# Reordering within a pair: expansion, tanh, attention output and the passes over weights in a fused transformer tower on one core

**Profiler page.** The page is one execution under the profiler, slowest core; times in us unless marked ns, Lnnn a source line. Parts: engine busy times, 40 slices in busy tenths (PEclk is TensorE's granted clock), DMA queues, the critical chain, the costliest instruction groups (busy, mean ns, idle before and its releaser), DMA issues.

```text
span 598.7 us, 9145 instructions
## 1 busy us (share of the span) xinstructions
PE 527.1 (88%) x2919; PEld 314.6 (53%) x2934; DVE 449.0 (75%) x1122; ACT 249.9 (42%) x765; POOL 210.6 (35%) x421
## 2 busy tenths in 40 slices
PE   2789999989999999999999997983669999999994
PEld 1556556456456556555555544641226565565663
DVE  1255797887888788789789777485678898988863
ACT  1273273264246236226317327413335555554330
POOL 6503253353342232223213213021336666665311
PEclk9899999999999999999999999995669999999997
DMA  6800000000000000000000000004300000000000
GB/s 184 280 2 10 9 10 12 9 9 9 9 0 9 9 0 0 0 1 0 0 0 0 0 0 2 1 1 79 61 2 9 11 18 18 10 19 10 18 19 18
DMA packets 13518, 12.76 MB, mean 21 GB/s; under 512 B 2795, under 2 KB 12724, under 8 KB 13492
## 3 DMA queue, kind: packets, MB, share of 16 engines
q1 hardware_dynamic: 12212, 10.34, 6.6%
q0 software_dynamic: 1280, 2.11, 1.3%
HBM read 8.25 MB, written 2.10 MB: 17 GB/s over the span
## 4 chain that ended last, share of the span: by engine, by line
PE 41%; DVE 17%; issue 13%; POOL 11%; ACT 10%; SPq 4%; DMA 2%; DVEq 1%; POOLq 0%; ACTq 0%
PE psum L673 13%; ACT probs L1036 6%; PE psum L948 4%; POOL rstd L449 4%; SPq L392 4%; PE psum L978 3%; PE psum L591 3%; DVE stats L1327 3%; POOL hq L509 2%; PE psum L627 2%; POOL u_now L528 2%; POOL rstd L446 2%; PE psum L739 2%; PE psum L964 2%; PE psum L613 2%
## 5 line engine op out<-in xcount | busy, mean ns | idle before, releaser
L673 PE MATMUL psum<-expw_sb,n2T 128*128 128x512 f32 x256 | 116.5, 598 | 0.0
L446 POOL TENSOR_TENSOR rstd<-meanvar,ln_eps_col 128x1 f32<-128x1 f32 x64 | 17.6, 275 | 263.5 <-DVE meanvar L1331 263.4
L948 PE MATMUL psum<-wguT,n2T 128*128 128x512 f32 (+1 forms) x192 | 82.4, 580 | 0.0
L1036 ACT ACTIVATE probs<-psum,neg_max 128x128 f32<-128x128 f32 x256 | 68.7, 405 | 5.7 <-DVE neg_max L1350 5.5
L673 PEld LDWEIGHTS psum<-expw_sb,n2T 128*128 128x128 f32 x256 | 46.2, 190 | 45.9 <-issue 45.9
L1004 ACT ACTIVATE probsT<-psum 128x512 f32<-128x512 f32 (+2 forms) x88 | 39.6, 463 | 49.2 <-PE psum L627 30.8
L948 PEld LDWEIGHTS psum<-wguT,n2T 128*128 128x128 f32 x192 | 37.9, 198 | 39.3 <-issue 34.1
L1412 DVE SCALAR_TENSOR_TENSOR acc<-psum,g_w,acc 128x256 f32<-128x256 f32 x96 | 42.0, 479 | 12.4 <-PE psum L673 8.4
L978 PE MATMUL psum<-wdT,probsT 128*128 128x256 f32 x192 | 50.4, 406 | 0.1
L1183 ACT ACTIVATE probs<-u_now 64x16 f32<-64x16 f32 x128 | 27.3, 214 | 46.9 <-POOL u_now L528 29.8
L1350 DVE TENSOR_REDUCE neg_max<-psum 128x4 f32<-128x512 f32 x64 | 40.3, 681 | 5.3 <-remote 3.0
(11 more groups left out here) (172 smaller groups left out, 973.2 us busy)
## 6 DMA issues: line engine op xcount, KB each, us to landing
expw_sb<-in_expert_w SPq DMA_DIRECT2D x8, 256.0 KB
expw_sb<-hidden SPq DMA_DIRECT2D x16, 128.0 KB
result<-res SPq DMA_DIRECT2D x16, 128.0 KB
w_raw<-in_w_down SPq DMA_DIRECT2D x1, 704.0 KB, 9.3
w_raw<-in_w_gate SPq DMA_DIRECT2D x1, 640.0 KB, 7.2
w_raw<-in_w_up SPq DMA_DIRECT2D x1, 640.0 KB, 8.1
wexp_sb<-in_w_expand SPq DMA_DIRECT2D x1, 256.0 KB, 3.1
wproj_sb<-in_w_project SPq DMA_DIRECT2D x1, 256.0 KB, 3.2
```

Of the source, the lines that this page charges most:

```text
L673: last = mm(pq[:, g, :], n2T[:, u, k, :], expw_sb[:, k, EPQ * g:EPQ * (g + 1), :].rearrange("p e n -> p (e n)"), start=(k == 0), stop=(k = ...
L948: last = mm(pgu[u][:, c0:c1], xqT[:, u, k, :], wguT[:, k, c0:c1], start=(k == 0), stop=(k == KD - 1))
L1036: last = nc.scalar.activation(probs[:, u, h, :], pq[:, g, j * T:(j + 1) * T], ACT.Exp, bias=neg_max[:, u, h:h + 1])
```

**Starting point.**

| | us |
|---|---|
| median of 3 runs (lowest, highest) | 600.24 (599.64, 601.51) |
| the profiled execution, its whole time | 600.67 |
| its span, as the trace has it | 598.7 |
| DVE busy in the span | 449.0 (75%) |
| PE busy in the span | 527.1 (88%) |
| ACT and POOL busy | 249.9 (42%) and 210.6 (35%) |
| one pass of the loop, from 217.83 to 265.33 | 47.50 |
| PE, DVE, ACT, POOL busy in that pass | 44.66, 38.94, 19.94, 11.88 |

**Reference program.**

```python
h = _L0_tok_ref(x, domain_map, emb_table, W_exp, W_proj)      # gather, low-rank correction per domain
h = h + _L0_attn_ref(_layernorm(h), ...)                      # latent attention, 16 heads, causal softmax
h = h + _L0_ffn_ref(_layernorm(h), ...)                       # 8 experts, gated, all computed
h = h + _L1_attn_ref(_layernorm(h), conv_w, in_w, ...)        # recurrence below
h = h + _L1_ffn_ref(_layernorm(h), w_gate, w_up, w_down)      # linear layers with blockwise FP4 of x and w

# in _L1_attn_ref
conv_out  = sum(xp[:, j:j + Tx, :] * conv_w[:, j] for j in range(4))
projected = (x + conv_out) @ in_w.T + in_b
delta     = jnp.tanh(x @ dt_w.T + dt_b) @ tr_w.T
state     = silu(d_t + state) + p_t                           # scan over the 128 time steps
# in fp4_quant_dequant: scale = max|block of 16| / 6, round x / scale to the FP4 grid, times scale
```

**Change tried.** Four things are moved; nothing is added, removed or resized, and no semaphore is new.

- PE: `expand(0)` stands ahead of `recurrence_transposed(1, behind=1)`, `expand(1)` ahead of `ranks_behind()`.
- ACT: the copy n3T stands behind the first quarter of the exponentials of sequence 0 instead of ahead of it, the tanh behind the fourth instead of ahead of it.
- DVE: `attention_out` becomes `attention_scaled` (reciprocal and multiply) and `attention_added` (addition and statistics). For sequence 0, `ln_apply` of LayerNorm 0 for sequence 1 stands between the two.
- DVE: the weight passes 5 and 6 stand behind `ln_apply(1, 0)` and no longer ahead of it, pass 8 ahead of the attention output of sequence 1 and not behind it, pass 9 in `mix(1)` ahead of its last quarter.

```diff
 # PE
+                if front:
+                    expand(0)
                 if rec:
                     recurrence_transposed(1, behind=1)
                 if front:
-                    expand(0)
+                    expand(1)
                 if rec:
                     ranks_behind()
-                if front:
-                    expand(1)
 # ACT
-                if rec:
-                    recurrence_transposed(1, behind=1)
                 if back:
                     for g in range(QUARTERS):
-                        if g == 3 and rec:
-                            rank_inputs(0, 2, 1)
                         exps(0, g)
+                        if g == 0 and rec:
+                            recurrence_transposed(1, behind=1)
+                    if rec:
+                        rank_inputs(0, 2, 1)
 # DVE
-                def attention_out(u):
+                def attention_scaled(u):
...
+                def attention_added(u):
                     dve.wait_ge(y_step, conv_steps(dve, i, 4, 2 * u + 2))
...
                     for g in range(QUARTERS):
+                        if (u, g) == (1, 3):
+                            weights(9)
                         dve.wait_ge(moe_done[g], n[u])
...
-                    for u in (0, 1):
-                        ln_apply(0, u, fn[u], seq(hidden, i + 1, u), n_tok[:, u, :])
-                if back:
-                    attention_out(0)
+                    ln_apply(0, 0, fn[0], seq(hidden, i + 1, 0), n_tok[:, 0, :])
+                if back:
+                    attention_scaled(0)
+                if front:
+                    ln_apply(0, 1, fn[1], seq(hidden, i + 1, 1), n_tok[:, 1, :])
+                if back:
+                    attention_added(0)
+                    ln_apply(1, 0, n[0], seq(hidden, i, 0), n2_tok[:, 0, :])
                     weights(5)
                     weights(6)
-                    ln_apply(1, 0, n[0], seq(hidden, i, 0), n2_tok[:, 0, :])
                     weights(7)
                     gate(0)
                     gate_weights(0)
-                    attention_out(1)
                     weights(8)
-                    weights(9)
+                    attention_scaled(1)
+                    attention_added(1)
                     ln_apply(1, 1, n[1], seq(hidden, i, 1), n2_tok[:, 1, :])
                     mix(0)
```

**Outcome.** Faster: a run takes 1.5% less time than it did.

The changed kernel takes **592.14 us** (median of 4 runs, 590.89 to 593.54) where the kernel before takes 600.66 beside it (4 runs, 599.64 to 601.51): a ratio of 0.9854, 95% interval 0.9827 to 0.9881. The forecast was 593.9, in a range from 591.0 to 598.0. A second comparison (E11) gave 592.23 against 602.40, 0.9825 (0.9783 to 0.9868): the changed kernel repeats to 0.1 us, and the kernel before, whose runs spread from 599 to 607 over all comparisons, does not.

What follows compares the result with a forecast made beforehand. PE, busy 88%, was taken to gain only where it waits, with DVE the bound at the start of a pass. Six passes at -1.33 + 0.24 = -1.09 give -6.5, the last pair +0.2: -6.3, so 593.9 us, range 591.0 to 598.0.

Steps and rivals of the forecast that it cites:

- LayerNorm 1 of sequence 0: First part: n2_tok of sequence 0 comes in time, so PE's compress-to-gate stretch falls from 2.79 to 1.78 us, -1.01 a pass.
- a pass is paid for twice: Claim that weight passes beside LayerNorm 1 cost twice: where they hold up DVE, and where they slow POOL.
- LayerNorm 1 of sequence 1: Second part: with pass 8 ahead (+0.93) and POOL faster (-1.25), n2_tok comes 1.33 us earlier, both parts together worth 1.33.
- Pass 9 in the mix: Weight pass 9, 0.93 us of DVE in mix(1), fits the 0.95 DVE idles waiting for the experts: cost 0.
- The start of the pass: Third part: DVE's first convolution step, behind a POOL product, takes 0.58 instead of 0.34 us: +0.24 a pass.
- The low bound of the forecast: At the start of a pass, -0.2 if DVE's three later convolution steps run nearer to 0.44 us: 591.0.
- Pass 0: Loop pass without weight passes or a recurrence behind, where PE waits for no n2_tok: change 0.
- The last pair: No expansion covers the wait for n3T, and ACT's exponentials wait for the first maximum: at most 0.38, taken +0.2 us.
- the first (the start eats the gain): Rival at the start of a pass: DVE's convolution waits for the late copy, 0.7 a pass, 596.7 us; chance 0.15.
- the second: Rival in the mix: pass 9 finds no cover on DVE and its 0.93 us counts, 599.5 us; chance 0.07.
- the third: Rival at LayerNorm 1: POOL's long rstd steps are not due to weight passes; slower, 603.9 us; chance 0.04.
- the fourth (the waits at the start go too): Rival: PE's 0.40 and quarter 3's 0.2 go too, as DVE's convolution gets quicker, 590.4 us; chance 0.06.

Runs made afterwards that it cites:

- E11: The changed kernel as it is, timed again in a second comparison: 592.23 us, ratio 0.9825 to the kernel before.
- E4: The kernel before with only weight passes 5 and 6 moved behind ln_apply(1, 0): 599.84 us, ratio 0.9936.
- E5: The kernel before with only the attention output of sequence 0 split around ln_apply(0, 1), weight passes staying: 593.08 us (one run).
- E6: The changed kernel with weight pass 8 also put into mix(1), directly ahead of pass 9: 595.48 us (one run).
- E3: The kernel before with only the PE and ACT parts of the change, DVE as before: 605.04 us, ratio 0.9996.
- E7: The changed kernel with POOL's half of the convolution over 8 of 128 columns, the rest left out: 589.09 us (one run).
- E8: E1 with the third of DVE's three later convolution steps moved behind the first two maxima of sequence 1: 588.89 us, ratio 0.9755.
- E10: E9 with the next pair's first maximum (quarter 0, sequence 0) taken ahead of LayerNorm 2's application to sequence 1: 583.11 us, ratio 0.9671.
- E9: E8 with both maskings of the token expansion also moved behind the maxima of sequence 1: 589.23 us (one run).
- E1: The changed kernel, but in the last pair n3T is copied ahead of the exponentials, as before: 593.08 us, ratio 0.9816.
- E2: The kernel before with only DVE's part of the change, PE and ACT as before: 594.4 us, ratio 0.9854.

**Why the prediction held, step by step.**

- **LayerNorm 1 of sequence 0, -1.01.** Right in size and reason. The gate matmul starts 24.76 us after xT and started 25.77 after it. E4 and E5 show its two terms apart; the addition's was 0.82 and not 0.59, since the three steps ahead of it overlap and start about 0.3 us apart, not 0.39. PE's cap hides that. The reading that a pass is paid for twice does not hold here: DVE idled 0.44 us behind the passes at both places, so only POOL's delay was paid.
- **LayerNorm 1 of sequence 1.** POOL's part, 2.08 to 0.83, was right (0.82). Pass 8 was mis-sized: 0.93, the distance from pass 8 to pass 9, was taken as its price. That distance includes the wait of one pass for the result of the other. In front of a step that doesn't depend on it, it cost 243.66 - 242.86 = 0.80. So this part gave 0.45 beyond the first and not 0.32. PE could use it only because a second figure was off too: the forecast had PE free 249.74 - 217.83 = 31.91 us after xT, by taking the bracketed 0.36 for the whole wait. Without a wait the transposes start 0.11 behind L681 (in E6, 247.81 and 247.70), so PE was free at about 31.75, and started them at 31.82.
- **Pass 9 in the mix, 0.** Right; the gap closed from 0.95 to 0.17, not below 0.1, as the same 0.80 in place of 0.93 explains. E6 shows that a second pass would have cost.
- **The start of the pass, +0.24.** This is the term that failed. Its mechanism was right, the first step took 0.58 as named, but the steps behind it were taken at the mean of three unequal ones, and two of them got 0.11 shorter each beside products. The low bound of the forecast had allowed that they would. E3 puts the part at 0 in a pass without a fall of the clock (47.52 against 47.50), and the exponentials of sequence 1 start 0.03 later after xT (8.72), not 0.2. That PE would now wait for n3T ahead of the rank matmul was right (0.78). As for the Trainium skill's rule (SBUF — State Buffer, Who interferes with whom): the first product runs from 220.07 for 0.61 us in the changed kernel and the step started at 220.25; waiting it out and then taking 0.34 would end at 221.02, and the step ended at 220.83. So the step did not wait the product out in full, and the whole effect on the pass was nil; for a step with one input the rule speaks of a two-port mode only, and no run shows which mode this one had.
- **The sum in a pass.** -1.01 + (0.80 - 1.25) = -1.46, against -1.47 measured. Forecast -1.09; 0.24 of the difference is the start, 0.13 is pass 8.
- **Pass 0, 0.** Right: 43.28 and 43.30 (44.13 in E11, with a fall of the clock).
- **The last pair, +0.2.** Wrong in the profiles of the changed kernel: +1.4. The forecast saw that there is no expansion to cover the wait for n3T, and capped the loss at 0.38, the copy's own length. But the copy is behind four exponentials, which wait for the first maximum, so it came 1.14 us later (PE waits 1.61 and waited 0.47). That alone costs 0.26, as E6 and E7 show, and the +0.2 fits it in size, though not for the reason given. What it left out is the fall of the granted clock behind the longer waits, which came in three profiles of five and cost 1.0 to 3.4 us more.
- **The total.** 6 x 0.38 more gain in the passes and 1.2 more loss in the last pair give -6.3 - 2.3 + 1.2 = -7.4, a time of 592.8; 592.14 is within what start and end vary by. That the forecast came within 2 us is in part luck: the two misses, of 2.3 and 1.2, have opposite signs. The two comparisons show 8.5 and 10.2 us between the kernels, more than the 7.4 of the stretches; falls of the clock in single passes of the kernel before would do that, but its one profile has none in the loop, so this is not shown.

Of the rivals, the first (the start eats the gain) is excluded by E3, the second by the 0.17 us still idle in the mix, the third by the 0.82 of rstd. Of the fourth (the waits at the start go too) the wait for n3_tok went, but others came in its place; its sum took 0.3 us a pass for waits that it named as 0.40 and 0.2. E8 and E10 together show that the start of the pass held another 1.5 us (46.03 to 44.56), but what ended them was an earlier maximum and a shorter DVE chain, not the order on PE and ACT.

**What stays open:** why PE takes 2 us more or less from the start of the span to xT of pass 0 and in the scan, in executions of one kernel. Also, what sets off a fall of the clock in one pass, or one last pair, and not in the next with the same waits, and how much of the gain over the kernel before is due to fewer of them.

**What to carry to other kernels.**

Where one engine works for a short serial chain over several engines (here a LayerNorm over DVE, POOL and back), a filler instruction beside it costs what it slows on the other engine (0.5 and 1.26 us here), even where its own length is hidden; put it behind the chain, into a gap that ends in a wait for the bottleneck engine. Removing the waits of an engine by giving it other work to do first only moves them; follow each wait back to the event that starts it, which here was one maximum: to take it before an idle 0.33 us was worth 1.07 us a pass once DVE's chain had been shortened (E8, E9), where all of the reordering on PE and ACT was worth nothing in an undisturbed pass. And look at the last round of a loop by itself: what covers a wait in the steady state may not be there. Last, one profile is one execution: the same waits came with and without a fall of the clock, so a price read from a slow stretch has to be looked for in a second profile.

**What the runs showed of the hardware beyond what was expected.**

- PE's granted clock fell to its 1.2 GHz level behind two waits of 0.82 and 1.61 us with 0.44 us of work between, for some 3 us (changed kernel and E11) or 9 us (E3); behind the same two waits in E7, and behind 1.16 and 1.61 in E6, it stayed at 2.4 GHz, as it did behind 0.82 and 0.47 (before, E1) and 1.01 and 0.47 (E10). A single wait of 0.8 us was followed by a fall in three passes of 24 (E2, E4). The Trainium skill describes such falls where PE's bursts are separated by waits (TensorE: Matmul & The Clock Gate, HAM oscillation — how this bites in real kernels); here they follow much shorter waits, and not each time.
- The same DVE step over 128x256 out of SBUF (L1463) takes 0.51 us beside POOL's small steps of E7, 0.72 beside POOL's products (changed kernel) and 0.83 beside its additions (L1459, before), and POOL's product goes from 0.61 to 0.79 beside it. Both give way.
- A weight pass of 0.88 us costs 0.93 in front of a step that needs its result (before, 248.38 to 249.31) and 0.80 in front of one that doesn't (changed kernel, 242.86 to 243.66).
- POOL's two rstd steps take 0.82 us with nothing of that kind on DVE, 1.34 beside two one-input passes of 0.53 and 2.08 beside two two-input passes of 0.89 (changed kernel).
